# Token and weight scales turned on VectorE before they are written to rows, and the fourth token tile quantised later

**Profile.** The page is one execution under the profiler, slowest core; times in us unless marked ns, Lnnn a source line. Parts: engine busy times, 40 slices in busy tenths (PEclk is TensorE's granted clock), DMA queues, the critical chain, the costliest instruction groups (busy, mean ns, idle before and its releaser), DMA issues.

```text
span 680.1 us, 12314 instructions; the slowest of 8 cores (672.7 to 680.1 us)
## 1 busy us (share of the span) xinstructions
PE 593.4 (87%) x3326; PEld 305.6 (45%) x3392; DVE 394.2 (58%) x783; ACT 280.5 (41%) x788; POOL 210.7 (31%) x349
## 2 busy tenths in 40 slices
PE   2999999999999699999999999203964999999997
PEld 1445555555555355555555555101431444444444
DVE  6757766666666365676676665103635565665722
ACT  3465666556665256555565565101431101111110
POOL 2423434234233133333343333101411232332323
PEclk9999999999999799999999999755995999999999
DMA  8982221644344834534525516845694254654232
GB/s 262 295 212 79 90 82 50 139 102 102 79 96 48 130 85 88 115 79 98 108 76 109 111 31 79 45 18 81 114 180 168 78 202 169 121 198 164 92 110 92
DMA packets 33138, 77.80 MB, mean 114 GB/s; under 512 B 8624, under 2 KB 9008, under 8 KB 32688
## 3 DMA queue, kind: packets, MB, share of 16 engines
q1 hardware_dynamic: 27792, 61.77, 32.6%
q0 software_dynamic: 5136, 15.21, 17.0%
q10 hardware_dynamic: 144, 0.03, 0.0%
HBM read 75.40 MB, written 8.41 MB: 123 GB/s over the span
## 4 chain that ended last, share of the span: by engine, by line
PE 77%; DMA 17%; DVE 2%; issue 2%; SPq 1%; another core or an unknown queue 0%; ACT 0%; POOL 0%; DVEq 0%; ACTq 0%; POOLq 0%
PE psP L1003 27%; PE psO L1175 16%; PE psP L1000 15%; PE psP L1097 7%; DMA token_rows<-sm 6%; PE psT L963 4%; DMA xs<-x_fm 4%; DMA sw_r<-qk_r 3%; DMA zt_r<-wvg 2%; PE psO L1060 2%; PE psO L1056 2%; PE psS L1081 1%; DMA wt_r<-token_rows 1%; PE psC L1031 1%; PE psP L1018 1%
## 5 line engine op out<-in xcount | busy, mean ns | idle before, releaser
L1003 PE MATMUL psP<-wt_r,xn_r 128*128 128x512 bf16 x955 | 229.9, 381 | 1.8
L1003 PEld LDWEIGHTS psP<-wt_r,xn_r 128*128 128x128 bf16 x992 | 92.2, 98 | 90.6 <-issue 2.4
L443 POOL TENSOR_TENSOR ep<-ep 128x1 f32<-128x1 f32 x128 | 45.9, 359 | 260.6 <-DVE ep L567 256.4
L1000 PE MATMUL psP<-xn_r,wt_r 128*128 128x512 bf16 x501 | 124.4, 391 | 2.4 <-DVE wt_r L719 1.2
L1175 PE MATMUL psO<-xn_r,zt_r 128*128 128x512 bf16 (+1 forms) x502 | 113.6, 382 | 8.4 <-DMA xn_r<-wo 7.8
L445 POOL TENSOR_TENSOR ep<-ep,sm 128x1 f32<-128x1 f32 x128 | 83.9, 655 | 19.3 <-POOL ep L443 1.4
L855 ACT CAST vt<-psP 128x256 bf16<-128x256 f32 x126 | 47.0, 373 | 90.6 <-PE psP L1003 81.9
L576 DVE SCALAR_TENSOR_TENSOR zs<-psO,ep,gs 128x256 bf16<-128x256 f32 x128 | 61.7, 482 | 37.7 <-POOL ep L445 37.0
L507 POOL TENSOR_TENSOR wt_r<-sw_r,wt_r 128x512 f32<-128x512 f32 (+1 forms) x32 | 49.4, 1544 | 106.3 <-DVE sw_r L805 106.3
L548 DVE TENSOR_TENSOR scb<-psC,msk 128x128 bf16<-128x128 f32 x128 | 36.7, 287 | 77.6 <-PE psC L1031 75.4
L1175 PEld LDWEIGHTS psO<-xn_r,zt_r 128*128 128x128 bf16 x512 | 50.7, 99 | 68.5 <-issue 11.5
(11 more groups left out here) (79 smaller groups left out, 702.2 us busy)
## 6 DMA issues: line engine op xcount, KB each, us to landing
zt_r<-x_tm SPq DMA_DIRECT2D x16, 512.0 KB, 8.8
sw_r<-qk_r SPq DMA_DIRECT2D x64, 128.0 KB, 2.3
xs<-x_tm SPq DMA_DIRECT2D x16, 512.0 KB, 4.3
xs<-x_fm SPq DMA_DIRECT2D x16, 512.0 KB, 4.8
wt_r<-x_tm SPq DMA_DIRECT2D x16, 512.0 KB, 4.0
out<-wt_r SPq DMA_DIRECT2D x31, 256.0 KB, 2.5
wt_r<-wvg POOLq DMA_DIRECT2D x14, 512.0 KB, 6.6
xs<-rhsT SPq DMA_DIRECT2D x8, 512.0 KB, 3.6
```

The lines of the kernel that those rows point to most:

```text
L443: step(g.tensor_tensor(ycl[:, c:c + 1], wcl[:, c:c + 1], ssq[:, c:c + 1], ALU.add))
L1000: ins = t.matmul(b[:, 0:512], wqk[h % 2][:, c, 128 * k:128 * k + 128], xnT[:, tg, c, :], start=(c == 0), stop=(c == NC - 1))
L1003: ins = t.matmul(b[:, 0:512], xnT[:, tg, c, 128 * (k - 2):128 * (k - 2) + 128], wvg[h % 2][:, c, :], start=(c == 0), stop=(c == NC - 1))
```

**Timings so far.**

| What | Value |
|---|---|
| Median of 3 runs (lowest to highest) | 683.37 us (679.69 to 683.52) |
| The profiled execution: time, span of its slowest core | 681.67 us, 680.1 us |
| Spans of the eight cores | 672.7 to 680.1 us |
| TensorE matmul busy | 593.4 us (87%) |
| VectorE, ScalarE, GpSimd busy | 394.2, 280.5, 210.7 us |
| Granted TensorE clock, mean of the core | 0.952 |
| HBM read, written | 75.40 MB, 8.41 MB |

**Reference program.**

```python
# L0_attn_x: (8, 2048, 1024) f32; one sequence of 2048 tokens per core
xn = layernorm(x)                                   # over 1024 features
q, k = xn @ wq, xn @ wk * 128**-0.5                 # 8 heads of 128
v, g = xn @ wv, xn @ wg                             # 8 heads of 256
qr, kr = rotate(q), rotate(k)                       # by sin and cos of the position
qk = einsum('bhik,bhjk->bhij', qr, kr) * decay_mask
out = (qk / clip(abs(qk.sum(-1)), 1.0)) @ v         # then RMS norm over the 256
s = (silu(g) * rmsnorm(out)) @ wo                   # (2048, 2048) @ (2048, 1024)
lhs_scale = max(abs(xn), axis=features) / 127       # one per token
rhs_scale = max(abs(rhs), axis=in_features) / 127   # one per output feature
f = (int8(xn / lhs_scale) @ int8(rhs / rhs_scale)) * lhs_scale * rhs_scale
return x + s * silu(f)
```

**Modification.** Each set of scales lies as a column for each tile in `sm`. VectorE now turns the columns in squares of 32x32 (`v.transpose`) into `rsct` and `qrt`, after which each partition holds 32 consecutive scales of one tile, and the writes to DRAM become four transfers with pieces of 128 bytes instead of writes with elements of 4 bytes. The unused columns that are turned with the weight scales are set to zero at the start. `quantise(3)` moves from before the last gated tile to behind `ffn_drain(2)`. SyncE issues the features of tile 3 ahead of the second group of token rows, holds those of tile 4 and the loads of `xf` until the last part of `wo` is in, and puts the features of tile 5 behind them. Some loads of `x` (tiles 10 to 13) and one half of a weight load of head 2 move one unit later.

```diff
--- before.py
+++ after.py
@@ -189,6 +189,8 @@
     mv = sb("mv", 32, F32)
     sm = sb("sm", 160, F32)
     ep = sb("ep", 40, F32)
+    qrt = sb("qrt", 32, F32)
+    rsct = sb("rsct", 32, F32)
 
     xnT = xn_r.bitcast(BF16).rearrange("p (g c t) -> p g c t", g=4, c=8)
     wo = xn_r.bitcast(BF16).rearrange("p (c f) -> p c f", c=16)
@@ -291,7 +293,7 @@
     s_z = sem("z_tile")
     s_rope = sem("roped")
     s_side = sem("side_done")
-    s_rq = sem("rhs_rounded")
+    s_turn = sem("weight_scales_turned")
     s_rows = sem("token_scales")
     s_qn = sem("q_rounded")
     s_fD = sem("ffn_drained")
@@ -340,14 +342,14 @@
             s.dma_start(out=sw[0:64, p, :], in_=qk[64:128, p, :]).then_inc(s_swp[p], 16)
             s.dma_start(out=sw[64:128, p, :], in_=qk[0:64, p, :]).then_inc(s_swp[p], 16)
             if u == 0:
-                x_loads(s, range(8, 12))
+                x_loads(s, range(8, 10))
             if u == 1:
+                x_loads(s, range(10, 12))
+            if u == 2:
 
                 s.wait_ge(s_cA, 2)
                 s.wait_ge(s_cD, 3)
-                x_loads(s, range(12, 13))
-            if u == 2:
-                x_loads(s, range(13, 14))
+                x_loads(s, range(12, 14))
                 s.dma_start(out=cs[:, 2048:4096], in_=d_cs[:, 2048:4096]).then_inc(s_cs[2], 16)
             if u == 3:
                 x_loads(s, range(14, 16))
@@ -361,11 +363,12 @@
                             ).then_inc(s_sin[n % 2], 16)
             if u == R0 + NC:
 
-                s.wait_ge(s_side, NC)
-                s.dma_start(out=d_rsc.rearrange("n p -> p n"), in_=rsc,
-                            allow_slow_non_contiguous=True).then_inc(s_rsc[0], 16)
+                s.wait_ge(s_turn, 1)
+                for b in range(4):
+                    s.dma_start(out=d_rsc[:, 32 * b:32 * b + 32], in_=rsct[32 * b:32 * b + NC, :]
+                                ).then_inc(s_rsc[0], 16)
             if u == R0 + NC + 1:
-                s.wait_ge(s_rsc[0], 16)
+                s.wait_ge(s_rsc[0], 64)
                 s.dma_start(out=rsb.rearrange("p (n r) -> p n r", n=NC),
                             in_=d_rsc.unsqueeze(0).to_broadcast([128, NC, 128])).then_inc(s_rsc[1], 16)
             if u == R0 + NC + NT:
@@ -374,20 +377,23 @@
                     x_features(s, i)
 
                 s.wait_ge(s_rows, 1)
-                for k, col in enumerate((s3, ms)):
-                    s.dma_start(out=d_qr[k].rearrange("i p -> p i"), in_=col,
-                                allow_slow_non_contiguous=True).then_inc(s_qro, 16)
-                s.wait_ge(s_qro, 32)
+                for b in range(4):
+                    s.dma_start(out=d_qr.rearrange("k i p -> (k i) p")[:, 32 * b:32 * b + 32],
+                                in_=qrt[32 * b:32 * b + 32, :]).then_inc(s_qro, 16)
+                s.wait_ge(s_qro, 64)
                 s.wait_ge(s_fill, 6 * 28)
                 token_rows(s, 0)
             if u == NU - 1:
                 x_features(s, 2)
         s.wait_ge(s_fill, 6 * NU)
+        x_features(s, 3)
         token_rows(s, 1)
+
+        s.wait_ge(s_wo[3], 16)
+        x_features(s, 4)
         for i in range(NXF):
             s.dma_start(out=xf[i], in_=d_x[128 * i:128 * i + 128, :]).then_inc(s_xf[i], 16)
-        for i in range(3, 6):
-            x_features(s, i)
+        x_features(s, 5)
         for i in range(NT):
             for hf in range(2 if i < NT - 1 else 1):
                 s.wait_ge(s_fot, 2 * i + hf + 1)
@@ -457,6 +463,8 @@
             if u == NU:
                 g.wait_ge(s_fill, 6 * u)
                 out_weights(3)
+            if u == 7:
+                head_wvg(g, 2, 1)
 
             if u == 0:
                 for i in range(4, 8):
@@ -488,7 +496,6 @@
                 g.wait_ge(s_fill, 6 * 6)
                 head_wqk(g, 2)
                 head_wvg(g, 2, 0)
-                head_wvg(g, 2, 1)
             if 8 <= u < 28 and u % 4 < 3:
 
                 g.wait_ge(s_fill, 6 * (u - u % 4))
@@ -645,6 +652,9 @@
             v.wait_ge(s_v, nv[0])
 
             v.tensor_scalar(dst, xt, MAGIC, MAGIC, ALU.add, ALU.subtract).then_inc(s_side, 1)
+            if n == NC - 1:
+
+                v.transpose(rsct, sm[:, 128:160]).then_inc(s_turn, 1)
 
         def row_scales():
 
@@ -664,7 +674,9 @@
             v.wait_ge(s_v, nv[0])
             step(v.tensor_tensor(s3, tm, rsd, ALU.mult))
             v.wait_ge(s_v, nv[0])
-            v.tensor_tensor(c3(ms), c3(s3), mean, ALU.mult).then_inc(s_rows, 1)
+            step(v.tensor_tensor(c3(ms), c3(s3), mean, ALU.mult))
+            v.wait_ge(s_v, nv[0])
+            v.transpose(qrt, sm[:, 64:96]).then_inc(s_rows, 1)
 
         def q_tile(i):
             return xs[:, 1024 * (i % 2):1024 * (i % 2) + 1024].rearrange("p (c t) -> p c t", c=NC)
@@ -705,6 +717,7 @@
                                 ALU.mult).then_inc(s_fD, 1)
 
         v.memset(hlf, -0.5)
+        v.memset(sm[:, 128:160], 0.0)
         v.memset(vt, 0.0).then_inc(s_init, 1)
         for i in range(8):
             if i == 0:
@@ -789,11 +802,10 @@
             if u == NU:
                 ffn_drain(1)
             ztile(4 * a + 2)
-            if u == NU:
-                quantise(3)
         floor(4 * NU - 1)
         ztile(4 * NU - 1)
         ffn_drain(2)
+        quantise(3)
         for i in range(NT):
             for hf in range(2):
                 n = 2 * i + hf
```

**Predicted.** TensorE was taken to bound the kernel nearly everywhere, with the change acting where it does not. Gains of 39.6 + 2 + 5 + 8, less 2 us, some 53 us from 683.4 us, gave 630 us, range 621 to 642 us.

**After the run.** New time over old: 0.916, so faster.

The kernel after the change takes 625.21 us as a median, against 683.44 us for the kernel before in the same comparison. The ratio is 0.916, with a 95% interval of 0.911 to 0.921. Each median is over four executions, one of which (699.02 us before, 687.94 us after) fell in a slower state of the chip, and the ratio leaves these two out. The profiled execution took 624.26 us, with a slowest core of 622.7 us and a granted clock of 0.991 on that core, where it was 0.952.

A forecast was written before the change was run, and what follows sets the result against it.

The forecast's parts named there:

- The token scales: Unit 29: writes land in about 3 us, rows are in near 428 us, and nearly all of TensorE's 39.6 us wait goes.
- the term of 2 us for the collision: Around 430 us: transfers that now collide take 2 us off the summed gain.
- The clock: Group after TensorE's wait for the token rows: its clock no longer falls, which gives back about 2 us more.
- The weight scales: Unit 14: their write slows the swap transfer behind it; the change gains about 5 us on TensorE.
- The final stage: TensorE's waits for the last wo part (7.83 us, shrinks) and last gated tile (5.83 us, goes): 8 of 13.66 us gained.
- The rival in which the pieces queue as long as the elements: Writes queue behind features and wo, rows stay late, final stage held longer: about 692 us; chance 0.01 slower by over 1%.

**Why the prediction was right, and which of its terms were off.**

The forecast was 630 us with a range of 621 to 642 us, and 625.21 us was measured. The direction and the main cause were right: a gain of 53 us was forecast and 58.2 us was measured, most of it where the token scales are written.

**The main cause.** In the kernel before, the token scales were written to DRAM as 4096 elements of 4 bytes, and TensorE stood 39.6 us behind the broadcast that had to follow. With that write alone put back into the kernel after, the time went from 626.29 to 662.15 us: 35.9 us of a total of 61.3 us (687.62 to 626.29 us in the same comparison). With half of the elements put back TensorE stood 23.7 us, with all of them 38.8 us, with none 3.9 us. With all of them, and no load on GpSimd's software queue beside them, the write took 34.0 us and TensorE stood 29.1 us.

The Trainium skill says in "DMA: Bandwidth & Descriptors", section "Rules for kernel authors", that a non-contiguous last dimension "Lowers to one descriptor per element". The trace agrees: 4096 token scales and 1024 weight scales gave way to 160 pieces, 4960 fewer, and the packets under 512 B fell by 4912 (8624 to 3712).

**The token scales: 39.6 us forecast, with 2 us taken off for colliding transfers; 35.9 us measured.** The forecast had the rows in 13.5 us after the first issue (414.52 to 428 us), just as VectorE asks for them. They came after some 18.3 us (404.97 to 423.28 us), and VectorE waited 4.9 us. The writes took 6.2 us from the first issue where 4.5 us had been left, and the broadcast, taken at its old 9.02 us, took 12.06 us beside the first part of wo. With that part of wo issued one unit later TensorE's wait was 0.3 us. So the term of 2 us for the collision was of the right kind and too small.

**The clock: 2 us forecast, nothing gained there on the slowest core.** The forecast took it that the wait would go and TensorE's clock would stay up. But 3.95 us of standing remained, and the clock fell there too: granted clock 1.00 from 411 to 420 us, 0.50 (the level of 1.2 GHz) from 426 to 430 us. The eight matmuls of the next group took 3.62 us, and at the high level (2.4 GHz) they take 1.89 us. The next two groups together took 5.8 us before (470.94 to 476.74 us) and 5.75 us after (426.08 to 431.83 us). The rows of the slowest core and of core 3 of the same execution:

```profile
424.85 0.37 PE L1072 MATMUL psO<-vt,scb 128*128 128x257 bf16 x1 [3.95 <-DVE scb L555]
426.08 3.62 PE L1015 MATMUL psP<-wt_r,xn_r 128*128 128x512 bf16 x8
```

```profile
421.59 0.27 PE L1072 MATMUL psO<-vt,scb 128*128 128x257 bf16 x1 [2.61 <-DVE scb L555]
422.39 1.89 PE L1015 MATMUL psP<-wt_r,xn_r 128*128 128x512 bf16 x8
```

Core 3 stood 2.61 us and kept its clock, and so did core 6 (2.56 us) and core 0 (3.48 us); core 1 lost it after 2.92 us. So the gain came on three of eight cores, but not on the one that sets the time.

**The weight scales: 5 us forecast, 9.2 us in the two traces and 12.1 us in the run.** This term was too small. It counted only TensorE's wait of 5.60 us for the rotated queries and keys, behind a swap of 12.39 us. It left out the slow group behind that wait (eight matmuls at the low level of the clock, 3.62 against 1.89 us), and about 1 us lost a little earlier, where ScalarE's copies came late. With the elements of the weight scales alone put back the kernel took 638.38 us against 626.29 us. The mechanism was also only part of it: in the kernel before, core 3 stood 0.90 us for those queries and keys and 3.54 us for a copy by ScalarE.

**The final stage: 8 us forecast, 11.6 us measured.** The wait for the last part of wo went from 7.83 to 2.95 us with the new order of the transfers, in which the loads of xf follow that part. The wait of 5.83 us for the last gated tile went altogether, and some 1 to 2 us of slow clock with it. The forecast gave this wait to the move of quantise(3), the quantising of the fourth token tile. That move was not needed: with it alone undone the kernel took 625.45 against 626.29 us. The new order of the transfers was enough: the features of tile 3 are issued first. VectorE had waited 15.39 us for them, and now they are in before it asks. With the order of transfers and the move both undone the kernel took 637.84 us. Whether the move would have been enough with the old order of transfers was not tried.

**Why the sum held.** The token scales came out 4 us below their term and the clock 2 us, the weight scales 7 us and the final stage 4 us above theirs, and 2 us had been taken off for collisions. That these errors cancelled in part, so that the time fell 5 us from the forecast, is luck; that the largest term was nearly right is not. The three parts, each put back alone, give 35.9 + 12.1 + 11.6 = 59.6 us against 61.3 us for all: they hardly overlap, as each held TensorE at a place of its own.

**The rival in which the pieces queue as long as the elements** did not come: behind 1 MB of features the last of them landed in 4.07 us.

**What to carry to other kernels.**

Look at the issues to landing of the smallest transfers, not only of the largest: 16 KB in elements of 4 bytes held TensorE for 39.6 us here, longer than anything else in the trace. Turning 32 columns in squares of 32x32 on VectorE took 0.20 and 0.21 us and made pieces of 128 bytes of them. A wait on TensorE can cost more than its own length: on the slowest cores the matmuls behind 39.6 us and behind 3.95 us of standing were equally slow, while on three of the eight cores waits of 2.6 to 3.5 us left the clock up. So do not count on the slow group going when a wait only gets shorter. And before an operation is moved on its engine, ask which transfer it waits for: putting that transfer first was enough here.

**What the runs showed of the hardware that was not expected.**

- **Elements hold more than their own queue.** While half of the token scales went out by elements, the load of wo on the software queue crept. The transfers of that run from 416 to 428 us:

```profile
DMA packets 179, 0.05 MB, mean 4 GB/s; under 512 B 155, under 2 KB 155, under 8 KB 179
q0 software_dynamic: 24, 0.05, 76.1%
```

  The 24 packets of that load filled 76% of the engines' time. It landed 27.8 us after its issue, against 14.5 us in the kernel after. Which part of the path they stood in is not shown.
- **Issuing stalls too.** With a write by elements ahead of it, SyncE's issue of the pieces took 23.30 us in place of 2.39 us, and in the run with all token scales by elements the two issues took 21.36 us. In these runs SyncE waits for all of these writes to land before its next transfer, so what the stall costs by itself is not shown.
- **Landing comes after the packets.** In the run with elements and wo later, no packet is recorded from 432 to 440 us, and the write landed at 439.95 us (405.93 + 34.02). All 4096 elements are among the 4176 packets under 512 B recorded from 405 to 432 us.
- **The price of an element.** 34.02 us for 4096 elements is 8.3 ns for each, with the 8 us in which no packet is recorded counted in. The Trainium skill names about 10.5 ns for a packet of a small load issued by GpSimd ("DMA: Bandwidth & Descriptors", section "Measured"), from which an estimate for 4096 is 43 us. These are writes issued by SyncE: the one with nothing on the software queue took less, and the one beside the load of wo, 46.69 us, more.
- **What stays open.** ScalarE's copy of a projection in unit 14 came about 2 us later than its input in the kernel before (input done by 213.7 us, copy at 215.63 us), while the weight scales had just gone out by elements. The kernel after has no such gap. With the elements of the weight scales alone put back it was 3.5 us (212.67 to 216.21 us), so it comes with the elements; in what way, no run shows.
